# A graph transformer layer on one core: other dummy products, a later place for the first bias products, and another order of the first loads

## The diff under test

Four things change. The 16 dummy transposes of the identity become 16 fp32r products of 512 columns on a tile that VectorE fills. The wq and wk bias products move behind the first pair's transposes, with the columns that VectorE makes of them, and the wv bias product moves behind the first scores. ScalarE waits for the k column. And x of the third pair is loaded behind w1 and ahead of w2 and the residual inputs, instead of behind all of them.

```diff
+        dense = sb("dense", [P, 512], F32R)
...
-            for n, w in (("w1", w1), ("w2", w2)):
+            def load_w(n, w):
                 sp.dma_start(raw[n][:, :, :], w.rearrange("(k p) n -> p k n", p=P)).then_inc(dma_w[n], 16)
+            load_w("w1", w1)
+            sp.wait_ge(d_nx, UNIT)
+            sp.sem_inc(sp_alone, 1)
+            load_x(2 * UNIT, 0)
+            load_w("w2", w2)
             load_x_res(0, 0)
             load_x_res(UNIT, 1)
...
-            for s in range(-2, FIRST):
+            for s in range(-1, FIRST):
                 slot(UNIT * s, s % 2, lambda k: s + k >= 0)
...
+            def keep_busy(n):
+                for _ in range(n):
+                    nc.tensor.matmul(att[:, 1, :], dense[:, 0:P], dense[:, :], start=True, stop=True)
...
             def prologue():
-                pe.wait_ge(p_ident, 1)
-                for _ in range(16):
-                    nc.tensor.transpose(att[:, 0, 0:P], ident[:, :], ident[:, :])
+                pe.wait_ge(d_dense, 1)
+                keep_busy(16)
+                nx_transpose(0)
                 pe.wait_ge(dma_cols, 16)
                 pe.wait_ge(dma_w["wq"], 16)
                 bias_behind(mlp[:, 0:DC], "wq", 1, 0, DC).then_inc(s_bcol, 1)
                 pe.wait_ge(dma_w["wk"], 16)
                 bias_behind(mix[:, 0:DC], "wk", 1, 0, DC).then_inc(s_bcol, 1)
-                nx_transpose(0)
-                pe.wait_ge(dma_w["wv"], 16)
-                pe.wait_ge(d_bq, 2)
-                bias_behind(mlp[:, 0:DC], "wv", 1, 0, DC).then_inc(s_bcol, 1)
                 pe.wait_ge(d_nxT, 8)
                 project_qk(0, "wk", 1)
                 project_qk(0, "wq", 0)
...
                 scores(0)
+                pe.wait_ge(dma_w["wv"], 16)
+                bias_behind(mlp[:, 0:DC], "wv", 1, 0, DC).then_inc(s_bcol, 1)
                 pe.wait_ge(dma_w["wo"], 16)
                 pe.wait_ge(d_bv, 1)
                 bias_out()
...
                 weight_high_plain("wo", 0, DC)
+                act.wait_ge(d_bk, 1)
                 k_out(0)
                 q_out(0)
...
             def prologue():
+                dve.memset(dense[:, :].bitcast(F32), 0.7).then_inc(d_dense, 1)
                 dve.wait_ge(dma_cols, 16)
                 ln1_stats(0, 0)
                 weight_low("wq", 1, 0, 0, DC)
                 ln1_apply(0, 0)
-                bias_column(1, mix[:, 0:DC], d_bk)
+                weight_low("wk", 2, 0, 0, DC)
+                nxT_low(0)
                 bias_column(0, mlp[:, 0:DC], d_bq)
                 scale_bq()
-                weight_low("wk", 2, 0, 0, DC)
-                nxT_low(0)
+                bias_column(1, mix[:, 0:DC], d_bk)
                 ln1_stats(1 * UNIT, 1)
```

More of the change, by code:

```diff
@@ L130, in gnn_layer @@
         dma_adj = sem("dma_adj")
-        p_ident, p_const = sem("p_ident"), sem("p_const")
+        p_ident, p_const, d_dense = sem("p_ident"), sem("p_const"), sem("d_dense")
         a_whi, d_wlo = sem("a_whi"), sem("d_wlo")
```

## The program it belongs to

```python
nx = _ln(x, ln1_g, ln1_b)
q = (nx @ wq + bq).reshape(b, s, H, HD).transpose(0, 2, 1, 3)   # k and v alike
bias = jnp.where(adj_matrix > 0, 0.1 * edge_attr_matrix * adjf, -jnp.inf)[:, None]
scores = jnp.einsum('bhqd,bhkd->bhqk', q, k) / np.sqrt(HD) + bias
attn = jax.nn.softmax(scores, axis=-1)
out = jnp.einsum('bhqk,bhkd->bhqd', attn, v)
out = out.transpose(0, 2, 1, 3).reshape(b, s, d)
x1 = residual + (out @ wo + bo)
n2 = _ln(x1, ln2_g, ln2_b)
mlp = jax.nn.gelu(n2 @ w1 + b1, approximate=False) @ w2 + b2
return x1 + mlp
```

## Baseline

| | before |
|---|---|
| median of 3 executions | 724.63 us (724.52 to 725.0) |
| profiled execution, its own time | 725.99 us |
| span in the profile | 724.2 us |
| TensorE (PE) busy | 712.9 us, 98% |
| VectorE (DVE) busy | 605.5 us, 84% |
| ScalarE (ACT) busy | 487.8 us, 67% |
| GpSimd (POOL) busy | 283.5 us, 39% |
| mean granted TensorE clock | 0.992 |

### One profiled run, no edit

The page is one execution under the profiler, slowest core; times in us unless marked ns, Lnnn a source line. Parts: engine busy times, 40 slices in busy tenths (PEclk is TensorE's granted clock), DMA queues, the critical chain, the costliest instruction groups (busy, mean ns, idle before and its releaser), DMA issues.

```text
span 724.2 us, 22087 instructions
## 1 busy us (share of the span) xinstructions
PE 712.9 (98%) x7500; PEld 696.7 (96%) x7500; DVE 605.5 (84%) x2161; ACT 487.8 (67%) x1575; POOL 283.5 (39%) x328
## 2 busy tenths in 40 slices
PE   8899999999999999999999999999999999999998
PEld 8789999999999999999999999999999999999997
DVE  4899888888787988878888787988878888877874
ACT  3587767676577775667676577775667676667731
POOL 1353543324443234443324443234443324443310
PEclk8999999999999999999999999999999999999999
DMA  9101111001111011111001111011111101110000
GB/s 288 41 23 38 53 52 53 30 22 50 51 51 51 24 45 33 51 51 51 27 24 51 51 51 51 23 44 34 51 51 51 24 27 52 37 38 31 17 16 30
DMA packets 37539, 33.23 MB, mean 46 GB/s; under 512 B 2304, under 2 KB 37120, under 8 KB 37504
## 3 DMA queue, kind: packets, MB, share of 16 engines
q1 hardware_dynamic: 36416, 31.74, 14.4%
q10 hardware_dynamic: 1088, 1.05, 0.4%
HBM read 24.39 MB, written 8.39 MB: 45 GB/s over the span
## 4 chain that ended last, share of the span: by engine, by line
PE 94%; DVE 2%; DMA 1%; SPq 1%; issue 1%; POOL 0%; ACT 0%; DVEq 0%; POOLq 0%; ACTq 0%
PE step L163 30%; PE mlp L168 25%; PE att L366 7%; PE mix L168 6%; PE mix L163 6%; PE att L168 6%; PE att L357 5%; PE mix L377 4%; PE step L393 3%; PE step L331 2%; DMA x_in<-in_x_dram 1%; SPq L194 1%; DVE sneg L798 1%; POOL prob L269 0%; DVE probT L809 0%
## 5 line engine op out<-in xcount | busy, mean ns | idle before, releaser
L269 POOL TENSOR_TENSOR prob<-prob,rinv 128x512 f32<-128x512 f32 x128 | 130.4, 1041 | 371.7 <-DVE rinv L805 371.6
L651 ACT ACTIVATE prob<-sneg,mneg 128x128 f32<-128x128 f32 x512 | 198.3, 390 | 5.1 <-DVE mneg L798 3.5
L168 PE MATMUL mlp<-w_lo,h_hi 128*128 128x256 f32 x512 | 145.8, 285 | 0.0
L168 PE MATMUL mlp<-w_hi,h_lo 128*128 128x256 f32 x512 | 142.9, 279 | 0.0
L168 PE MATMUL mlp<-w_hi,h_hi 128*128 128x256 f32 x512 | 142.9, 279 | 0.0
L643 ACT ACTIVATE h<-step,bias_col 128x256 f32<-128x256 f32 x192 | 78.8, 472 | 80.4 <-DVE h_lo L747 45.2
L798 DVE CUSTOM_DVE_ANT_0 sneg<-att,edge_bias 128x128 f32<-128x128 f32 x512 | 114.5, 284 | 0.3 <-issue 0.2
L163 PE MATMUL step<-n2T_hi,w_lo 128*128 128x256 f32 x384 | 110.2, 287 | 0.0
L747 DVE TENSOR_TENSOR h_lo<-h,h_hi 128x512 fp32r<-128x512 f32 x128 | 99.5, 777 | 12.8
L163 PE MATMUL step<-n2T_hi,w_hi 128*128 128x256 f32 x384 | 107.4, 280 | 0.0
L163 PE MATMUL step<-n2T_lo,w_hi 128*128 128x256 f32 x384 | 107.1, 279 | 0.0
(11 more groups left out here) (115 smaller groups left out, 1888.4 us busy)
## 6 DMA issues: line engine op xcount, KB each, us to landing
x_in<-in_x_dram SPq DMA_DIRECT2D x32, 256.0 KB, 2.7
x_res<-in_x_dram SPq DMA_DIRECT2D x32, 256.0 KB, 2.7
out_dram<-y SPq DMA_DIRECT2D x32, 256.0 KB, 2.2
adj_in<-in_adj_dram SPq DMA_DIRECT2D x32, 128.0 KB, 2.5
w_raw<-in_L_gnn_w_dram SPq DMA_DIRECT2D x2, 1024.0 KB, 12.2
wq_raw<-in_L_gnn_wq_dram ACTq DMA_DIRECT2D x1, 256.0 KB, 3.9
wk_raw<-in_L_gnn_wk_dram ACTq DMA_DIRECT2D x1, 256.0 KB, 4.2
wv_raw<-in_L_gnn_wv_dram ACTq DMA_DIRECT2D x1, 256.0 KB, 5.4
```

Of the source, the lines that this page charges most:

```text
L168: mm = nc.tensor.matmul(psum, l, r[:, k, :], start=first and t == 0, stop=last and t == 2, skip_group_check=skip)
L269: pool.tensor_tensor(prob[:, j, heads, :], prob[:, j, heads, :], rinv[:, j, heads].unsqueeze(2).to_broadcast([P, 4, P]), ALU.mult).then_in ...
L651: e = act.activation(prob[:, j, hh, :], sneg[:, j, hh, :], ACT.Exp, bias=mneg[:, j, hh:hh + 1], scale=-1.0, accum_out=lsum[:, j, hh:hh + 1])
```

## A guess before measuring

The prediction took TensorE as busy for 98% of the span and the start-up as bound by the late load of the third pair's x: 724.6 - 1.0 (earlier score maxima) - 0.4 (half clock spared) = 723.2 us, range 721.2 to 725.0.

## On the chip

The change makes the kernel faster by 0.34%. The table sets the medians of 5 executions each beside the two profiled executions.

The account below looks back on a forecast made before the run.

Parts of the forecast that it names:

- The case that the sum was made for: Start-up: dummies end near 5 us, the idle stretch up to 8.2 loses the clock again; 723.2 us.
- The late load was the gate: Start-up: VectorE waited 4.52 us for the third pair's x, TensorE 3.04 us behind it; the new load order removes that wait.
- The dummies were put at an end near 5 us: TensorE's start: the dummies end near 5 us like the transposes they replace, and idling up to 8.2 loses the clock.
- The moved bias products: Behind the first transposes: sixteen products take some 2.8 us from 8.9, projections begin near 11.7; about 0.6 us reaches the scores.
- The estimate of 19.9 us for the first score maxima: VectorE's start-up: scores end near 19.6, first maxima start near 19.9 instead of 20.91, a gain of 1.0 us.
- The second stretch at half clock: TensorE at 23 to 24 us: a shorter stall at 20 to 22 may spare it, worth 0.4 us.
- The branch named for the case that the dummies keep the clock: Start-up: if dense dummies keep the clock, projections gain about 2 us more, near 721.3 us.

## Review

### Why the prediction was right on the direction and low on the gain

The forecast was 723.2 us with a range of 721.2 to 725.0; the median came to 721.97, inside it and on the faster side. It had a gain of 1.4 us where 3.0 us were measured. The main cause of the gain is a pair of changes that work together. The dummies last until 7.4 us and bring TensorE into the first projections at full clock, which lets the first scores start at 15.4 instead of 17.8 us; and the early load of the third pair's x lets VectorE take the score maxima soon after the scores, at 16.9 instead of 20.9. The early load alone, put into the kernel before, took 723.61 us, a ratio of 0.9987. The long dummies and the moved bias products without the early load took 725.96 us, 1.0016, slower than before. Together the ratio is 0.9966. What the long dummies are worth depends on the bias products. With these moved, as in the change, the kernel takes 725.50 us with the old short dummies and 721.97 with the long ones. With these in their old places, the two times are 723.61 and 722.85 us, a difference that the intervals do not confirm. No run has the long dummies alone.

That the time lies inside the range is in part luck. The case that the sum was made for, dummies that end near 5 us and a low clock behind them, took 725.23 and 725.50 us when it was built, and both lie above the range.

**The late load was the gate: right.** The prediction read VectorE's wait of 4.52 us for x, and TensorE's of 3.04 us behind it, as the bound of the start-up. Both are gone or nearly so (0 and 0.44 us). With the old load order put back, VectorE again waited 3.77 us for x and TensorE 4.12 us.

**The dummies were put at an end near 5 us, and the clock was held to be lost: wrong, and this is the step that failed.** The prediction took sixteen dense products to last as long as the sixteen transposes, 3.7 us. They took 5.97 us, until 7.44. The clue was in the trace before: its dummy transposes started every 0.21 us, while the four transposes of the first norm, at 8.2 us, started about every 0.11 us, so TensorE was running at half clock at the start, though the record of the granted clock said 1.00 there. A product of 512 columns then costs about twice what it does at full clock: the dense dummies started every 0.43 us until 5.9 us, and every 0.23 us behind that. So the clock rose inside the dummies, and it stayed at full. The idling ahead of the first norm is not what changed: it was 0.91 us before and is 0.94 us now. Before, too, the rate doubled at 5.9 us, but TensorE did one-column bias products from 5.1 to 7.3 us where the long dummies now run, and the clock fell at 9.3 us. With 8 dense products, which ended at 5.24 us as the prediction had it for all, the projections went every 0.21 us until 16.4 and the kernel took 725.23 us, 1.0004, no gain at all. With 36 of the old transposes, which lasted until 8.2 to 8.4 us, it took 721.88 us, 0.9963, the whole gain. So it is the duration of the dummies, not their kind. The Trainium skill states on its page "TensorE: Matmul & The Clock Gate", in the section "What's actually happening", that "the default state is throttled, and activity releases the throttle". The trace of the whole change agrees: its dense dummies started every 0.43 us at first, and the doubled rate came at 5.9 us, after 4.4 us of them.

**The moved bias products were priced too high, at 2.8 us: they took 1.84 us.** The price assumed the low clock. At full clock the projections began at 10.58 us and not at 11.7, against 10.41 before. At the low clock the price was too low: with 8 dense products as dummies the sixteen took 3.4 us, and the projections began at 12.45. With these products back in their old places the kernel took 722.85 us, 0.9982 (0.9972 to 0.9993), which cannot be told from the whole change by the intervals. Under the short dummies the move does harm: with the early load and the old dummies, the kernel took 723.61 us with the bias products in their old places and 725.50 with them moved. There it leaves TensorE idle for 2.98 us ahead of the first norm, and the projections go at half clock until 16.9 us.

**The estimate of 19.9 us for the first score maxima fell with the clock: they started at 16.9.** With the early load alone they started at 18.98, and with 8 dense products, where the clock was as low as the estimate had it, at 20.57. The whole change was forecast to bring them 1.0 us forward, and brought them 4.0 us forward.

**The second stretch at half clock, priced at 0.4 us: right that a shorter stall spares it, low in size.** The stall is TensorE's wait ahead of the product for the output bias, 3.04 us before and 0.44 us after. The clock is at full from 22.9 to 26.4 us, where it was at half. The lead grew from 4.03 us at the first maxima to 4.73 us at the third pair's scores, by 0.7 us. It grew by the same 0.7 us in each of the five other traces in which the stall was shorter, 0.44 to 1.43 us instead of 3.04, and in which no half clock followed it, also with 8 dense products, where the maxima came only 0.34 us earlier than before.

**The branch named for the case that the dummies keep the clock gave 721.3 us.** That is what happened, and its time was 0.7 us from the median. It should have been the main case, since the rate of the dummies could be counted.

The profiled executions overstate the gain (spans 4.3 us apart, medians 3.0), since single executions of the kernel before differ: 723.4 to 726.7 us over 33. The 11 with a mean granted clock of 1.000 took 723.4 to 724.6 us and the 12 with 0.992 or 0.993 took 724.7 to 725.5; the profiled one, with 0.992, is not of the first sort. So the lost 0.7 us behind the stall, read from that trace, need not be in every execution.

### What to carry to other kernels

Count the rate of TensorE's first products before pricing dummies: at half clock they last twice as long, and here dummies that ended at 5.2 to 5.3 us with nothing behind them until 8.3 left no gain even with the early load (1.0004 and 1.0005). Work that is moved away from behind the dummies leaves a hole, which cost 1.9 us here until longer dummies filled it (723.61 to 725.50 us). Where two waits meet at one instruction, removing either shows little or even costs (0.9987 and 1.0016 here, 0.9966 together), so follow both chains to the point where they join and change them together. A transfer that the first work needs should be queued ahead of large ones that are needed later, even at the price of a wait in the queue's engine.

### What the runs showed of the hardware

- TensorE ran at half clock from its first instruction while the record of the granted clock said 1.00: with 8 dense products as dummies the record reads 1.00 throughout the start, while the projection products start every 0.21 us up to 16.4 us and every 0.12 us behind that. The mean granted clock of a run is no measure of this: that kernel's profiled execution has 1.0 and took 725.29 us.
- Identity transposes of float32 raise the clock as well as dense fp32r products do: 36 of them, the only work on TensorE up to 8.2 us, started every 0.21 us at first and every 0.11 us from 6.8 us on.
- The time of the clock's steps differs between executions: in the trace before, the clock fell at 9.3 us, and with only the load order changed, which leaves TensorE's instructions as they were, at 8.5 us. The same sixteen dense products, as TensorE's first work, took 5.97 us in the trace of the whole change, 6.33 with the old load order and 5.66 with the bias products in their old places.
- A stall can cost twice. With the old load order under the long dummies, TensorE idled 4.12 us and then ran at half clock until 27.1 us, and the kernel was 1.2 us slower than before. Behind stalls of 0.44 to 1.43 us at the same place, in six traces, the clock stayed at full.
